# Three shared-expert tiles interleaved with the last seven attention steps, in a one-core audio-tower kernel

**Profiler page.** One profiled execution on the slowest core, in us unless ns is written; L12 is line 12 of the kernel. 1 busy time (PEld: TensorE's weight loads), 2 busy tenths in 40 slices (PEclk: granted clock), 3 DMA queues, 4 the chain that ended last, 5 costly groups with the idle time before them and its releaser, 6 DMA issues.

```text
span 1093.6 us, 28349 instructions
## 1 busy us (share of the span) xinstructions
PE 999.4 (91%) x8608; PEld 701.7 (64%) x8608; DVE 796.2 (73%) x2405; ACT 670.2 (61%) x1578; POOL 552.1 (50%) x820
## 2 busy tenths in 40 slices
PE   2469999999999999999996989999999999999991
PEld 2356777777777787777763445666666666666661
DVE  5458888888888888888884698666666666666661
ACT  0168889888988989899996333444444444444440
POOL 2385777676776776767743223333333333333330
PEclk9879999999999999999998899999999999999996
DMA  7244555555655655555431000000000000000000
GB/s 241 81 124 128 151 145 153 156 136 150 159 143 145 157 146 153 150 152 151 122 83 44 1 0 1 11 16 16 14 14 14 15 16 16 16 16 16 16 17 16
DMA packets 78534, 90.26 MB, mean 83 GB/s; under 512 B 23936, under 2 KB 69600, under 8 KB 78176
## 3 DMA queue, kind: packets, MB, share of 16 engines
q1 hardware_dynamic: 78432, 89.02, 30.4%
HBM read 43.79 MB, written 6.24 MB: 46 GB/s over the span
## 4 chain that ended last, share of the span: by engine, by line
PE 77%; DVE 7%; SPq 4%; DMA 4%; issue 4%; ACT 3%; POOL 1%; ACTq 0%; DVEq 0%; POOLq 0%
PE tok_b L1075 14%; PE s_bank L1075 10%; PE pool_b L1075 9%; PE max_b L1075 8%; PE lat_b_ L1075 8%; PE turn_b L1075 7%; PE q_bank L1075 6%; PE ctx_b L1222 5%; PE ctx_b L1075 3%; SPq L305 2%; PE pool_b L1120 2%; DMA q_b<-max_hlT 2%; DVE res L992 2%; PE turn_b L1233 2%; DMA xT<-in_x_t 1%
## 5 line engine op out<-in xcount | busy, mean ns | idle before, releaser
L484 POOL TENSOR_TENSOR q_b<-q_b,q_a 128x508 f16<-128x508 f32 x144 | 165.9, 1152 | 303.2 <-ACT q_a L681 303.2
L681 ACT ACTIVATE q_a<-q_b 128x508 f16<-128x508 f32 x144 | 90.2, 627 | 195.0 <-DVE q_b L980 193.5
L866 DVE TENSOR_REDUCE row_max<-max_b 127x4 f32<-127x508 f32 x192 | 130.4, 679 | 55.4 <-PE max_b L1075 55.0
L1075 PE MATMUL tok_b<-w_tok_s,xT 96*128 96x192 f32 (+1 forms) x512 | 121.2, 364 | 29.2 <-DMA xT<-in_x_t 25.9
L594 ACT ACTIVATE stage<-s_bank,exp_scale 127x508 f32<-127x508 f32 x192 | 129.8, 676 | 6.7 <-PE s_bank L1075 5.4
L1075 PEld LDWEIGHTS tok_b<-w_tok_s,xT 96*128 96x128 f32 (+1 forms) x512 | 87.2, 203 | 43.1 <-issue 23.0
L366 POOL TENSOR_TENSOR wins<-wins,win_e 127x768 f32<-127x768 f32 x64 | 94.0, 1468 | 11.0 <-issue 10.2
L980 DVE SCALAR_TENSOR_TENSOR q_b<-turn_b,inner_scale,q_a 128x508 f32<-128x508 f32 x72 | 53.8, 747 | 49.2 <-PE turn_b L1075 48.6
L980 DVE SCALAR_TENSOR_TENSOR q_b<-lat_b_,inner_scale,q_a 128x508 f32<-128x508 f32 x72 | 53.8, 747 | 49.0 <-PE lat_b_ L1075 48.6
L1075 PE MATMUL s_bank<-q_a,lat_a 128*127 128x508 f16 x192 | 78.1, 407 | 11.3 <-ACT stage L594 5.9
L859 DVE TENSOR_TENSOR q_lows<-q_bank,q_pair 128x254 f16<-128x254 f32 x192 | 79.9, 416 | 11.6 <-ACT q_pair L574 9.1
(11 more groups left out here) (181 smaller groups left out, 3016.6 us busy)
## 6 DMA issues: line engine op xcount, KB each, us to landing
wins<-in_x SPq DMA_DIRECT2D x64, 384.0 KB, 3.5
q_a<-q_pair SPq DMA_DIRECT2D x256, 95.2 KB, 2.2
xT<-in_x_t SPq DMA_DIRECT2D x64, 192.0 KB, 3.0
q_b<-q_lows SPq DMA_DIRECT2D x128, 95.2 KB, 2.2
out<-res SPq DMA_DIRECT2D x16, 381.0 KB
z2T<-in_w SPq DMA_DIRECT2D x2, 1728.0 KB, 9.4
score<-score SPq DMA_DIRECT2D x64, 1.0 KB
lat_b<-lat_a SPq DMA_DIRECT2D x64, 15.9 KB, 2.4
```

Of the source, the lines that this page charges most:

```text
L484: pool.tensor_tensor(inner_lo[:, half_, :], inner[:, half_, :], inner_hi[:, half_, :], ALU.subtract).then_inc(s["inner_lo_done"], 1)
L681: act.activation(inner_hi[:, half_, :], inner[:, half_, :], ACT.Copy).then_inc(s["inner_hi_done"], 1)
L866: dve.tensor_reduce(row_max[:, n % 2, :].rearrange("p (a q) -> p q a", a=2)[:, 2 * u:2 * u + 2, :], max_bank[0:P, 0:UW].rearrange("p (q a ...
L1075: return pe.matmul(out_, lhsT, rhs, start=start, stop=stop)
```

**Starting point.**

| what | value |
|---|---|
| time, median of 3 runs (lowest, highest) | 1096.61 us (1091.35, 1097.57) |
| profiled execution: its time, its span | 1095.47 us, 1093.6 us |
| TensorE matmul busy | 999.4 us (91%) |
| VectorE busy | 796.2 us (73%) |
| ScalarE busy | 670.2 us (61%) |
| GpSimd busy | 552.1 us (50%) |
| mean granted TensorE clock | 0.976 of full speed |

**Task.**

```python
h = tok(x)                                   # tanh scores, softmax over 4 frames, projection: (64, 127, 192)
h = h + attn(layernorm(h))                   # 12 heads, latent of rank 64
x2 = layernorm(h)
scores = sigmoid(x2 @ gate_weight.T)         # 8 experts in 4 groups; best 2 groups, then best 2 experts
...
y = sum over e of cw[:, e] * (silu(x2 @ w1[e].T) * (x2 @ w3[e].T)) @ w2[e].T
z = silu(x2 @ sw1.T) * (x2 @ sw3.T) @ sw2.T  # the shared expert
return h + y + z
```

**Patch.** Tiles 0, 1 and 2 of the shared expert are started inside the last seven attention steps (`B + 8` to `B + 14`): h1 and h3 of tile 0 at the ends of steps B + 8 and B + 9, of tile 1 at B + 10 and B + 11, the down projection of tile 0 at B + 12, and h1 and h3 of tile 2 at B + 13 and B + 14. The other engines take the matching work: silu at B + 9 and B + 11, the product at B + 10 and B + 12, the high half at B + 10 and B + 12, the low half at B + 11 and B + 13, and the first accumulate at B + 13. The one wait of TensorE for all attention work is split into shorter waits, each for the former readers of the banks that come next. The banks are dealt anew, so that the one of the second transposes and logits (`turn_bank`) is taken last. `gate_part(0)` comes directly behind the last attention step. ScalarE's tanh of the logits stays between the attention steps and the rest of the feed-forward work, and now has two silus ahead of it. The hardware loops of the feed-forward stage are written out on all engines, and the loop of the stores too.

```diff
-        banks = [tok_bank, pool_bank, lat_bank, turn_bank, q_bank, max_bank, s_bank, ctx_bank]
+        banks = [tok_bank, pool_bank, lat_bank, s_bank, q_bank, max_bank, ctx_bank, turn_bank]
...
@@ gpsimd, in the walk
+                if it == B + 11:
+                    inner_los(0, 0)
+                if it == B + 13:
+                    inner_los(1, 1)
...
-            with pool.Fori(1, NE * NG // 2) as q:
-                for m in range(2):
-                    inner_los(2 * q + m, m)
+            for n in range(2, NE * NG):
+                inner_los(n, n % 2)
...
@@ scalar, in the walk
+                if it == B + 9:
+                    silus(0, 0)
+                if it == B + 10:
+                    inner_his(0, 0)
+                if it == B + 11:
+                    silus(1, 1)
+                if it == B + 12:
+                    inner_his(1, 1)
 
             walk(step)
 
             act.wait_ge(s["logits_copied"], B)
             act.activation(logits[:], logits[:], ACT.Tanh, scale=gate_scale[0:P, :]).then_inc(s["gate_tanh"], 1)
...
+            for n in range(2, NE * NG):
+                silus(n, n % 2)
+                inner_his(n, n % 2)
...
@@ vector, in the walk
+                if it == B + 10:
+                    inners(0, 0)
+                if it == B + 12:
+                    inners(1, 1)
+                if it == B + 13:
+                    accumulate(0, 0, E, 0)
...
-            inners(0, 0)
-            for n in range(NG):
+            gate_part(0)
+            for n in range(1, NG):
                 inners(n + 1, (n + 1) % 2)
                 accumulate(n, n, E, n % 2)
                 gate_part(n)
...
@@ tensor, in the walk
+                if it == B + 8:
+                    wait_all(("score_done", B), ("maxT_copied", B), ("lat_lo", B), ("z2T_copied", TB),
+                             ("ffn_hi", 7), ("ffn_lo", 5))
+                    inner_layer(0, 0, E, 0, 0)
+                if it == B + 9:
+                    inner_layer(0, 0, E, 0, 2)
+                if it == B + 10:
+                    wait_all(("h_copied", B), ("exp_done", NU * B), ("z2T_copied", 3 * TB))
+                    inner_layer(1, 1, E, 1, 0)
+                if it == B + 11:
+                    inner_layer(1, 1, E, 1, 2)
+                if it == B + 12:
+                    wait_all(("q_lo", NU * B), ("max_done", NU * B), ("val_done", B), ("ctxT_copied", B))
+                    down(0, E, 0)
+                if it == B + 13:
+                    inner_layer(2, 2, E, 0, 0)
+                if it == B + 14:
+                    inner_layer(2, 2, E, 0, 2)
 
             walk(step)
...
+            wait_all(("logits_copied", B), ("res_done", B), ("z2T_copied", B))
+            down(1, E, 1)
+            for n in range(2, NG):
+                if n < NG - 1:
+                    up(n + 1, n + 1, E, (n + 1) % 2)
+                else:
+                    up(n + 1, 0, 0, 0)
+                down(n, E, n % 2)
+            for g in range(NG):
                 for e in range(E):
                     n = NG + E * g + e
                     if e < E - 1:
                         up(n + 1, g, e + 1, 1 - e % 2)
-                    elif not last:
+                    elif g < NG - 1:
                         up(n + 1, g + 1, 0, 0)
                     down(n, e, e % 2)
```

More of the change, by code:

```diff
@@ L338, in _ @@
             walk(step)
-            with sp.Fori(0, NG) as g:
+            for g in range(NG):
                 sp.wait_ge(s["acc_done"], E * (g + 1) + NG)
-                sp.dma_start(out[bass.ts(g, TB), :, :].rearrange("b p d -> p b d"),
-                             res[:, bass.ts(g, TB), :]).then_inc(s["stored"], 16)
+                sp.dma_start(out[TB * g:TB * g + TB, :, :].rearrange("b p d -> p b d"),
+                             res[:, TB * g:TB * g + TB, :]).then_inc(s["stored"], 16)
             sp.wait_ge(s["stored"], 16 * NG)
@@ L448, in second_lo, with inner_los @@
                                        ALU.subtract).then_inc(s["z2_done"], 1)
+            def inner_los(n, half_):
+                pool.wait_ge(s["inner_hi_done"], n + 1)
+                if n >= 2:
+                    pool.wait_ge(s["y_psum"], n - 1)
+                pool.tensor_tensor(inner_lo[:, half_, :], inner[:, half_, :], inner_hi[:, half_, :],
+                                   ALU.subtract).then_inc(s["inner_lo_done"], 1)
             def step(it):
@@ L476, in _ @@
                     pool.wait_ge(s["ranks_started"], started)
[L478 to L485, removed]
-            for m in range(2):
-                inner_los(m, m)
-            with pool.Fori(1, NE * NG // 2) as q:
-                for m in range(2):
-                    inner_los(2 * q + m, m)
+            for n in range(2, NE * NG):
+                inner_los(n, n % 2)
         @block.scalar
@@ L628, in copy_z2T, with silus, inner_his @@
                                    ACT.Copy).then_inc(s["z2T_copied"], 1)
+            def silus(n, half_):
+                act.wait_ge(s["h1_psum"], n + 1)
+                if n >= 2:
+                    act.wait_ge(s["inner_done"], n - 1)
+                act.activation(silu[:, half_, :], banks[half_][:, 0:TB * P], ACT.Silu,
+                               scale=power[:, W1:W1 + 1]).then_inc(s["silu_done"], 1)
+            def inner_his(n, half_):
+                act.wait_ge(s["inner_done"], n + 1)
+                if n >= 2:
+                    act.wait_ge(s["y_psum"], n - 1)
+                act.activation(inner_hi[:, half_, :], inner[:, half_, :], ACT.Copy).then_inc(s["inner_hi_done"], 1)
             def step(it):
@@ L929, in gate_logits, with inners, accumulate @@
                                       AX.X, ALU.add).then_inc(s["logits_copied"], 1)
+            def inners(n, half_):
+                dve.wait_ge(s["silu_done"], n + 1)
+                dve.wait_ge(s["h3_psum"], n + 1)
+                dve.scalar_tensor_tensor(inner[:, half_, :], banks[2 + half_][:, 0:GW], inner_scale[:],
+                                         silu[:, half_, :], ALU.mult, ALU.mult).then_inc(s["inner_done"], 1)
+            def accumulate(n, g, e, half_):
+                dve.wait_ge(s["y_psum"], n + 1)
+                if n >= 1:
+                    dve.wait_ge(s["acc_done"], n)
+                for b in range(TB):
+                    y = banks[4 + 2 * half_ + b // 2][0:P, (b % 2) * 256:(b % 2) * 256 + D]
+                    r = res[:, TB * g + b, :]
+                    weight = down_scale[0:P, :] if e == E else choice[:, TB * g + b, e:e + 1]
+                    ins = dve.scalar_tensor_tensor(r, y, weight, r, ALU.mult, ALU.add)
+                ins.then_inc(s["acc_done"], 1)
             def step(it):
@@ L971, in step @@
                     split_lo(LO_SPLITS[it])
-            walk(step)
[L976 to L993, removed]
+                if it == B + 10:
[4 more added lines that the diff above has]
+                    accumulate(0, 0, E, 0)
+            walk(step)
             steps = [0]
@@ L1065, in experts @@
                     accumulate(n, g, e, e % 2)
-            with dve.Fori(0, NG - 1) as g:
-                experts(g)
-            experts(NG - 1, last=True)
+            for g in range(NG):
+                experts(g, last=(g == NG - 1))
         @block.tensor
@@ L1253, in gate_layer, with wait_all, inner_layer, up @@
                     last.then_inc(s["logit_psum"], 1)
+            def wait_all(*readers):
+                for name, count in readers:
+                    pe.wait_ge(s[name], count)
+            def inner_layer(n, g, e, half_, first):
+                z = z2T[:, TB * g:TB * g + TB, :, :]
+                cols = slice(e * I, (e + 1) * I)
+                hi, lo, read, done = ((w3_hi, w3_lo, "inner_done", "h3_psum") if first else
+                                      (w1_hi, w1_lo, "silu_done", "h1_psum"))
+                if n >= 2:
+                    pe.wait_ge(s[read], n - 1)
+                split_product(banks[first + half_][:, 0:TB * P], lambda tile, low: (lo if low else hi)[:, tile, cols],
+                              lambda tile, low: z[:, :, tile, :]).then_inc(s[done], 1)
+            def up(n, g, e, half_):
+                for first in (0, 2):
+                    inner_layer(n, g, e, half_, first)
+            def down(n, e, half_):
+                pe.wait_ge(s["inner_lo_done"], n + 1)
+                if n >= 2:
+                    pe.wait_ge(s["acc_done"], n - 1)
+                for b in range(TB):
+                    y = banks[4 + 2 * half_ + b // 2][0:P, (b % 2) * 256:(b % 2) * 256 + D]
+                    cols = slice(b * P, (b + 1) * P)
+                    mm(y, inner_hi[:, half_, cols], w2_hi[:, e, :], stop=False)
+                    mm(y, inner_hi[:, half_, cols], w2_lo[:, e, :], start=False, stop=False)
+                    last = mm(y, inner_lo[:, half_, cols], w2_hi[:, e, :], start=False)
+                last.then_inc(s["y_psum"], 1)
             def step(it):
```

**Forecast.** VectorE was taken to bound the expert choice and TensorE the work after it. `gate_part(0)` moving from 612.8 to 608.0 us, less 0.5 us for a third table load, gave about 4.5 us won, hence 1092.1 us, range 1087.5 to 1097.0.

**Outcome.** The kernel now needs 0.56% less time.

The kernel takes 1089.3 us (median of 6 runs) where the kernel before took 1095.68 us in the same comparison: ratio 0.9944, with a 95% interval of 0.9923 to 0.9964, about 6 us.

The account below looks back on a forecast made before the run.

Parts of the forecast that it names:

- The two limits: Behind the attention stage: VectorE busy 9.69 of 10 us during the expert choice, then TensorE without a gap, 100.00 of 100 us.
- The change is worth what the first gate part moves forward: At the start of `gate_part(0)`: moved from 612.83 to about 608 us, with work behind it unchanged.
- The table loads: ScalarE around the tanh: a second load of 1.28 us ahead, a third behind holding the next product back about 0.5 us.
- The tail's step: Six steps behind the last attention transposes, logits and transposes alternating with five-matmul groups: 1.8 us a step.
- The allowance for the low clock: In the attention tail: 1.5 us added for a part of it at the low clock.
- The feared case: Clock low through the whole tail: about 3.6 us a step, `gate_part(0)` at 617 us, kernel 1101 us; slower given 0.12.
- Writing out the loops can win nothing: Feed-forward loops behind `gate_part(0)`: no gain from writing them out where TensorE never idles.
- The forecast's own terms: Start of `gate_part(0)` from 612.8 to 608.0 us, less 0.5 us for the third load; stated as about 4.5 us won.

**Why the prediction was right in direction and low in size.**

Some terms recur here. The tail is the attention stage's last steps, the seam the passage from them to the feed-forward stage. The last exp is ScalarE's last exponential of the attention stage, ahead of all the changed work; a gate part is one piece of the expert choice on VectorE, and the first of them needs the last sequence's logits; an accumulate is VectorE's adding of a finished tile to the result.

**The main cause of the gain is that the first three shared-expert tiles run inside the attention tail.** Tiles moved with the hardware loops kept took 0.993 of the time before; loops and banks changed with no tile moved took 0.9996; seven five-matmul groups put into the tail with their results unused took 0.9993. In the profiled executions it took from the last exp to the end of the last accumulate 483.5 us before, 476.5 us after and 475.9 us with the loops kept, and 482.4 to 483.1 us in the four other kernels with no tile or one tile moved. What is won is the stretch from the last logits to the first gate part, 10.3 us before and 1.0 us after. Of the 9.3 us, 6.5 are VectorE's wait for the first tiles to pass through TensorE, ScalarE and GpSimd (7.3 us before, 0.8 after), and 2.8 are its own work on them, which now lies in the tail. The prediction gave 4.5 us; about 6 us were measured, and 1089.3 us lies in its range. It had put a gain of over 0.5% at 0.36 and a time within 0.5% at 0.52; the measured gain is 0.56%, with an interval that reaches to both sides of 0.5%.

**The two limits were read rightly.** It was said that VectorE sets the pace while the expert choice is computed, and TensorE behind it. Both stretches look the same after the change: 19.45 of 20 us for VectorE, 200.00 of 200 us for TensorE.

**"The change is worth what the first gate part moves forward" is too simple.** It held here (6.3 us forward, counted from the last exp, 6 us won) only because tiles 1 and 2 were ready as well. With tile 0 alone in the tail the first gate part was about 5 us earlier than before and the kernel was not faster (1.002). With VectorE's first gate parts put ahead of its work on the tiles, and no tile moved, it was 8.6 us earlier, and 3.2 us were won by the times and 0.9 us in the trace: VectorE got ahead by about 3 us, and then TensorE, whose tiles were no further than before, set the pace. A better mark is the second accumulate, which VectorE reaches with the first gate part done and tiles 0 and 1 ready. The step there carries through to the last accumulate: 6.1 us sooner at the second accumulate and 7.0 us at the end of the last in the kernel after, 7.6 and 7.6 us with the loops kept, 1.1 and 1.1 us with filler matmuls, 8.6 and 9.5 us where a one-column silu loads the table early. The kernels without hardware loops win some 0.9 us more on the way. With one tile it was 1.0 us later and 0.4 us sooner. The times agree with the places at the last accumulate within 1.5 us, but for two kernels: the gate parts put early (3.2 us won, 0.9 in the trace) and the one tile (2.2 us lost, 0.4 won in the trace). What moved those two times by some 2.5 us is not shown; in their traces it is not behind the last exp.

**The table loads were mis-sized.** The forecast put one more load of 1.28 us ahead of the tanh and one more behind it, 1.8 us in all on the path after the last logits. Neither exists: tanh runs between silus with no load, and the first gate part starts 0.95 us behind the start of the last logits. The only load, 1.28 us as before, moved into the tail and costs 1.1 us there: the logits lie 2.96 us apart around it and 1.8 us apart when a silu of one column takes the load earlier. The Trainium skill says in "ScalarE: Activation LUTs", section "Table sets: the hidden batching unit", that functions of one set need no load between them, and names exp with tanh; the trace before agrees for that pair (the tanh follows the exps, and the load comes with the first silu). That silu and tanh also go without a load here is what the trace after shows; that page of the Trainium skill does not list silu's set. The Trainium skill gives there, in the section "What ACT_TABLE_LOAD costs", 1283 ns for a load, and the trace has 1.28 us.

**The tail's step was sized rightly.** 1.8 us a step with a group of five matmuls in it was estimated; in the tail after, at the full clock and away from the load, logits come 1.8 us apart. The reason given, that the groups fill time that TensorE spent waiting, is half of it. Seven such groups added to the kernel before, with their results unused, put the last logits back by only 0.5 us, but each stands on the path with 1.08 us; ScalarE's copy passes behind it, and at the full clock the transposes take 0.34 instead of 0.52 us, so that logits come 1.82 us apart with the groups and 1.84 us without them at the low clock.

**The allowance for the low clock, 1.5 us, was of the right size, but it differs from one execution to the next.** In the profiled execution of after the granted clock was 0.50, the lower of its two levels (1.2 instead of 2.4 GHz), from about 592 to 598 us, and the first group took 2.12 us; with the loops kept the clock stayed at 1.00 through the whole tail, and the last logits came 1.5 us sooner (13.7 against 15.2 us behind the last exp). The feared case, a low clock through the whole tail, did not occur in the traces with three tiles moved; with one tile it nearly did, with 0.50 from about 589 to 600 us and again from 603 to 613 us.

**"Writing out the loops can win nothing" was nearly right.** From the first gate part to the last accumulate the kernels with hardware loops take 461.1 and 461.2 us, those without 460.2 and 460.3 us. 0.9 us is 0.1%, below what the times resolve; the saving lies in the part that VectorE sets, while TensorE has no gap in either form.

The sum, by places counted from the last exp: the stretch behind the last logits shrinks from 10.3 to 1.0 us, the tail grows by 3.1 us (12.1 to 15.2), and the stage behind takes 0.8 us less; 9.3 - 3.1 + 0.8 is 7.0 us in the two profiled executions, against 6.4 us between the medians. The tail's 3.1 us are about 0.5 for the groups (as with the filler), 1.1 for the load and 1.5 for the low clock.

The forecast's own terms give 4.3 us (612.8 - 608.0 - 0.5), where it says about 4.5, so 2.7 us more were won in the trace than they add up to: 1.2 because no load stands ahead of the tanh, 0.5 because none stands behind it, 0.8 in the stage behind, and 0.2 in the tail. That the tail fits (last logits ready 15.5 us behind the last exp by the forecast, 15.4 us in the trace) is partly luck: its terms, 592.9 + 6 x 1.8 + 1.5, give 605.2 and not about 606 us, and they lack the 1.1 us of the load that fell there.

**What to carry to other kernels.**

At a seam between two stages, look at the engine that will set the pace of the second one, and read how long passes there until it runs freely, and how much of that it idles. That stretch is what an overlap can win, less what it adds to the first stage: here 9.3 of 10.3 us, less 3.1 us. Move enough of the new stage that this engine finds its second and third piece of work ready, and not only the first: with one tile of three moved nothing was won. Filling the gap with independent work of the pacing engine helps only as far as the other engines' work is ahead too: with VectorE alone reordered, 3.2 us were won by the times, but of the 3 us that it got ahead only 0.9 us reached the end in the trace.

**What was not expected of the hardware.**

Tanh and silu alternate on ScalarE with no table load between them, while a first silu behind exps takes a load of 1.28 us.

TensorE's granted clock was not the same in executions of the same tail: 0.50 from about 592 to 598 us in the kernel after, 1.00 throughout with the hardware loops kept. With one tile moved it rose to 1.00 at about 600 us and fell again to 0.50 at about 603 us, and TensorE was busy 1.95 of 5 us from 600 us on; with filler groups it stayed at 1.00 from 589 us on. Filler matmuls in the tail were worth, net of their own time, 1.1 us in the trace and nothing that the times resolve.
